# Masking by GpSimd's select in the second self attention, with reordered turns and merged latent and feature maps

## The chip, the cores and the metric

The kernel runs on one core of a Trainium2 chip. The metric is the device time of one execution in microseconds (us); lower is better. Engines are called by their rows in the profile: PE (TensorE; PEld is its weight load), DVE (VectorE), ACT (ScalarE), POOL (GpSimd) and SP, whose queue carries the transfers.

## The reference, cut to what matters

A decoder of two layers works on 8 batches of 128 tokens by 256 features. Each sublayer adds its output to its input and normalises the sum. In order:

1. `attn0`: self attention with 16 pairs of heads, softmax of `attn1 - lam * attn2`.
2. `xattn0`: cross attention to a context of 128 tokens.
3. `mla0`: causal attention with keys, queries and values from a latent of 64 + 64 columns and rotary parts, then a router and a mixture of 8 experts (`moe0`).
4. `attn1`: causal attention without softmax:

```
q = layer_norm(q * gamma + beta);  k = layer_norm(k * gamma + beta)     # over 16 features of a head
attn = (q @ k.T / 4) ** 2, zero above the diagonal
out  = (attn @ v / (sum(attn) + eps)) @ Wo.T
```

5. A readout of the context (`xattn1`) and a mixture of 65 experts (`moe1`).

## The kernel before, in words

Each attention stage is a pipeline of turns, one batch to a turn. `walk` calls the `turn` function of every engine with the batch in progress (`now`), the one behind it (`before`), the one ahead (`after`) and the one two behind (`old`); the order of the calls in `turn` is the order in the engine's queue. An engine works its queue strictly in order, and engines wait for each other by semaphores, which `wait` computes from a phase, a step and a batch. The stages `attn0`, `xattn0` and `mla0` follow each other without a break (24 turns); `attn1` is a walk of its own (8 turns), in which PE and ACT use the functions `maps`. The expert stages are loops over blocks of weights.

In a softmax turn PE writes the 16 heads' scores into the PSUM tile `S` (4 banks, `scores_of`), DVE takes row maxima (`maxima`, into `mxp`), PE transposes them (`maxima_t`, line 1453), DVE folds them into the queries (`moved`), PE computes the scores again, transposed (`scores_t`), and ACT writes their exponentials into `PT` in two halves (`weigh`, line 636). PE then forms the outputs from `PT` (`weighted`, tile `OB`), ACT copies them (`OU`), PE transposes (line 1485), DVE divides (`O`), PE transposes again (line 1494), a copy makes `OT`, PE projects into `OB`, and DVE adds the input and normalises (`d2`: `z`, `bst`, `bag`, `bve`; POOL computes `rstd` as a power; DVE's `x_out` at line 1055 writes `X`).

In `mla0` the input of a batch is first scaled by an inverse root mean square: ACT squares (line 524), DVE and POOL make `rms` (lines 862, 454), ACT writes `xcur` (line 531), PE transposes it (line 1312) and multiplies by `wm_lat` (latent), `wm_kx` and `wm_kr` (rotary keys), `wm_up` and `wm_qr`. The router of a batch (`rtT` on ACT, line 667; `xm` on DVE; the low part `HTl` on POOL, line 465) runs two turns behind its attention.

In `attn1` PE writes queries and keys of a batch into bank `T[0]` (`w_qk`, 128x512). DVE computes the feature map in seven instructions (lines 917 to 934), with a square and a root by ACT between them (648, 653). PE transposes the result (`y`, line 1424), ACT makes `mv` and `stat` of it, PE writes scores to `S`; DVE multiplies each half by a triangle of ones into the SBUF tile `SM` (`masked`, line 999), and ACT squares `SM` into `PT` (line 632).

Of the kernel before, what the change touches and what calls it, by code (L numbers as in the profile page):

```python
# [76 lines left out]
def build(nc, t_in, out):  # L77
# [8 lines left out]
    MLA0 = Phase("mla0", dict(soft, rms_e=1, rms_p=1, xc0=1, xcur=1, lat_ps=1, lat_sb=1, rot_ps=1, qk_ps=1, rope_a=1, rope_b=1,  # L86
# [4 lines left out]
    ATTN1 = Phase("attn1", dict(attn, **norm, fm_g=1, fm_b=1, fm_s=1, fm_c=1, fm_q=1, fm_v=1, fm_e=1, fm_p=1, fm_r=1, fm_y=1, yt_ps=1,  # L91
# [8 lines left out]
    with ctx:  # L100
# [101 lines left out]
        QUADS = [slice(32 * g, 32 * g + 32) for g in range(4)]  # L202
        ident = CONST[:, C_ID:C_ID + P]
# [7 lines left out]
        s_mk, s_mk2 = sem("s_mk"), sem("s_mk2")  # L211
        s_init, s_pinit, s_lam, s_lame, s_lamp = sem("s_init"), sem("s_pinit"), sem("s_lam"), sem("s_lame"), sem("s_lamp")
# [199 lines left out]
        def walk(turn, eng, start=None, rule=None, experts=None, last=None, early=None, readout=None):  # L412
# [3 lines left out]
            for name, chain in (("moe0", [ATTN0, XATTN0, MLA0]), ("moe1", [ATTN1])):  # L416
# [4 lines left out]
                for n in range(-1, len(seq) + 2):  # L421
# [17 lines left out]
        def _(pool):  # L439
# [52 lines left out]
            def turn(now, before, after, old):  # L492
# [17 lines left out]
        def _(act):  # L510
# [50 lines left out]
            def k_pairs(ph, i):  # L561

                if ph is ATTN0:
                    wait(act, ph, "k_ps", i, 1)
                    wait(act, ph, "st_ps", i - 1)
                    head_pairs_and_one(i, t0[:, KC:2 * KC, :])
                if ph is MLA0:
# [11 lines left out]

            def q_stat(ph, i):  # L580

                wait(act, ph, "q_ps", i, 1)
                wait(act, ph, "st_ps", i - 1)
                if i == 0:
                    act.wait_ge(s_lam, 4)
                    act.activation(lam[:, 2:4], lam[:, 0:2], ACT.Exp).then_inc(s_lame, 1)
                    act.wait_ge(s_lam, 6)
                act.activation(stat[:, i % 2, :, :], t0[:, 0:KC, :], ACT.Copy, scale=qscale[:, 0:1]).then_inc(sems["qk_a"], 1)  # L588
# [134 lines left out]
            def maps(now, before, after):  # L723

                if after:
                    x_t(*after)
                if now:
                    y(*now)
                if before:
                    weigh(*before, 1)  # L730
                if before and not now:
                    first_group()
                if before:
                    outputs(*before)
                if after:
                    values(*after)
                    map_square(*after)
                if before:
                    o_t(*before)
                if now:  # L740
                    weigh(*now, 0)
                if after:
                    map_root(*after)

            def turn(now, before, after, old):
                if ATTN1 in [t_[0] for t_ in (now, before, after) if t_]:
                    maps(now, before, after)
                    return
                nxt = after[0] if after else None
                if nxt is MLA0:  # L750
                    square(*after)
                if now:
                    values(*now)
                if nxt is MLA0:
                    scaled(*after)
                if nxt in (ATTN0, XATTN0):
# [3 lines left out]
                if nxt is MLA0:  # L760
                    x_t(*after)
                    latent(*after)
                if nxt is XATTN0:
                    context_features(*after)
                if after:
# [3 lines left out]
                if now:  # L769
                    weigh(*now, 0)  # L770
                if router(old):
# [63 lines left out]
        def _(dve):  # L835
# [37 lines left out]
            def rope(ph, i):  # L873

                for s, tb, cc, dst in ((1, t1, C_SIN, rope2), (0, t0, C_COS, rope1)):
                    wait(dve, ph, "qk_ps" if s == 0 else "rot_ps", i, 1)
                    dve.tensor_tensor(dst[:, :, :], tb, CONST[:, cc:cc + P].unsqueeze(1).to_broadcast([P, 2 * KC, P]),
                                      ALU.mult).then_inc(sems["rope_a" if s == 0 else "rope_b"], 1)

                wait(dve, ph, "rope_a", i, 1)  # L880
# [3 lines left out]
                dve.tensor_tensor(raw[:, :, :], rope1[:, KC:2 * KC, :], rope2[:, KC:2 * KC, :], ALU.add).then_inc(sems["k_sb"], 1)  # L884
                dve.tensor_tensor(stat[:, i % 2, :, :], rope1[:, 0:KC, :], rope2[:, 0:KC, :], ALU.add).then_inc(sems["q_sb"], 1)
# [15 lines left out]
            def feature_map(ph, i, part):  # L901
# [6 lines left out]
                def g(c_):  # L908
                    return R["gb"][:, c_ * HD:c_ * HD + HD].unsqueeze(1).to_broadcast([P, 2 * NH, HD])

                def per_head(k):
                    return fms[:, k, :].unsqueeze(2).to_broadcast([P, 2 * NH, HD])
                if part == 0:
# [3 lines left out]
                    dve.tensor_tensor(fm1[:, :, :], src, g(0), ALU.mult).then_inc(sems["fm_g"], 1)  # L917
                    wait(dve, ph, "fm_g", i, 1)
                    dve.tensor_tensor(fm2[:, :, :], fm1[:, :, :], g(1), ALU.add).then_inc(sems["fm_b"], 1)
                    wait(dve, ph, "fm_b", i, 1)  # L920
                    dve.tensor_reduce(fms[:, 0, :], fm2[:, :, :], AX_X, ALU.add).then_inc(sems["fm_s"], 1)
                    wait(dve, ph, "fm_s", i, 1)
                    dve.scalar_tensor_tensor(fm1[:, :, :], in0=per_head(0), scalar=-1.0 / HD, in1=fm2[:, :, :],
                                             op0=ALU.mult, op1=ALU.add).then_inc(sems["fm_c"], 1)
# [5 lines left out]
                if part == 2:  # L930
# [3 lines left out]
                    dve.tensor_tensor(fm1[:, :, :], fm1[:, :, :], per_head(0), ALU.mult).then_inc(sems["fm_y"], 1)  # L934

# [58 lines left out]
            def masked(ph, i, h):  # L994

                hs = slice(8 * h, 8 * h + 8)
                wait(dve, ph, "s_ps", i, h + 1)
                wait(dve, ph, "exp", i)
                dve.tensor_tensor(SM[:, hs, :], S[:, 1024 * h:1024 * h + 1024].rearrange("p (h t) -> p h t", h=8),  # L999
                                  tri.unsqueeze(1).to_broadcast([P, 8, P]), ALU.mult).then_inc(sems["sub"], 1)  # L1000

# [11 lines left out]
            def maxima_t(ph, i):  # L1013
# [7 lines left out]
                ins.then_inc(sems["mt_sb"], 1)  # L1021

# [152 lines left out]
            def turn(now, before, after, old):  # L1175
# [697 lines left out]
```

## Time and profile before

| what | value |
|---|---|
| median of 3 runs (lowest to highest) | 823.27 us (820.54 to 824.15) |
| the profiled execution's own time | 820.19 us |
| its span in the trace | 818.4 us |
| busy over the span | PE 87%, DVE 66%, ACT 41%, POOL 6% |
| granted clock of PE, mean | 0.963 |

The span begins with the first instruction and ends with the last; 1.8 us of the profiled execution lie outside it. Stages by the trace: `attn0` to about 86 us, `xattn0` to 168, `mla0` to 285, `moe0` to 375, `attn1` to 486, readout and `moe1` to the end.

### The profile page before, as it was taken

The page shows a single profiled execution, that of the slowest core. Times are in us where ns is not written, and L with a number is a line of the kernel's source. Part 1 is how long each engine was busy: PE and PEld are TensorE (multiplying, and loading weights), DVE is VectorE, ACT ScalarE, POOL GpSimd, SP SyncE. Part 2 cuts the span into 40 slices and gives each one's busy share as a digit, 9 for nine tenths or more (in the row PEclk, how much of TensorE's full clock was granted, in tenths as well). Part 3 has the DMA queues.
Part 4 walks back from the last instruction along what each step waited for, and adds up shares of the span by engine and source line. Part 5 has one row for each costly group of instructions (what it writes and reads, how often), then busy time and mean ns, then how long its engine had stood idle before and what let it go on. Part 6 is the DMA issues. An engine that isn't in the chain of part 4 may idle for free.

```text
span 818.4 us, 15885 instructions
## 1 busy us (share of the span) xinstructions
PE 712.0 (87%) x5756; PEld 574.6 (70%) x5756; DVE 542.0 (66%) x1090; ACT 331.6 (41%) x627; POOL 46.7 (6%) x94
## 2 busy tenths in 40 slices
PE   6888899978898879995777776599999999999995
PEld 5666778866676648883444454388888888888884
DVE  2455556655656558768788648377777777777776
ACT  2444455653435334332454443133333333333341
POOL 0000111110112120000000001000000000000000
PEclk9999999999999999997899879799999999999998
DMA  8400000000000004311000000333434333343421
GB/s 294 158 2 2 2 2 2 2 2 1 2 2 1 2 2 135 120 41 38 1 1 1 1 1 0 81 95 110 115 92 132 90 116 108 97 127 90 124 81 52
DMA packets 19792, 47.57 MB, mean 58 GB/s; under 512 B 3029, under 2 KB 7253, under 8 KB 19742
## 3 DMA queue, kind: packets, MB, share of 16 engines
q1 hardware_dynamic: 19742, 46.89, 18.9%
q8 instruction: 33, 0.54, 0.3%
q14 instruction: 17, 0.14, 0.1%
HBM read 45.53 MB, written 1.35 MB: 57 GB/s over the span
## 4 chain that ended last, share of the span: by engine, by line
PE 69%; DVE 15%; ACT 6%; issue 6%; POOL 2%; DMA 1%; SPq 0%; DVEq 0%; ACTq 0%; POOLq 0%
PE T L1289 23%; PE S L1289 20%; PE OB L1289 11%; PE M L1289 10%; PE OB L1485 2%; DVE mxp L1009 2%; DVE SM L999 1%; PE S L1453 1%; ACT PT L632 1%; POOL rstd L454 1%; DVE X L1151 1%; ACT PT L636 1%; ACT mv L576 1%; PE M L1312 1%; PE T L1424 1%
## 5 line engine op out<-in xcount | busy, mean ns | idle before, releaser
L1289 PE MATMUL S<-blkl,hidh 128*128 128x256 f32 x328 | 93.8, 286 | 11.0 <-DVE hidl L1139 11.0
L710 ACT ACTIVATE hidh<-PT 128x512 fp32r<-128x512 f32 x82 | 51.9, 633 | 120.0 <-DVE PT L1134 120.0
L1289 PE MATMUL S<-blkh,hidh 128*128 128x256 f32 x328 | 93.3, 284 | 0.0
L1289 PE MATMUL S<-blkh,hidl 128*128 128x256 f32 x328 | 93.2, 284 | 0.0
L716 ACT ACTIVATE SM<-T 128x512 f32<-128x512 f32 x82 | 49.0, 598 | 100.0 <-PE T L1289 100.0
L1289 PEld LDWEIGHTS S<-blkl,hidh 128*128 128x128 f32 x328 | 62.9, 192 | 15.6 <-ACT hidh L710 12.1
L1009 DVE TENSOR_REDUCE mxp<-S 128x8 f32<-128x1024 f32 x48 | 56.5, 1220 | 23.6 <-PE S L1289 23.6
L1123 DVE SCALAR_TENSOR_TENSOR SM<-M,PR 128x512 f32<-128x512 f32 x40 | 27.7, 692 | 63.9 <-PE T L1289 51.6
L1289 PEld LDWEIGHTS S<-blkh,hidh 128*128 128x128 f32 x328 | 63.3, 193 | 3.4
L1289 PE MATMUL T<-HTl,blkh 128*128 128x512 f32 x164 | 65.6, 400 | 0.0
L1289 PE MATMUL T<-HTh,blkh 128*128 128x512 f32 x164 | 65.6, 400 | 0.0
L1289 PE MATMUL T<-HTh,blkl 128*128 128x512 f32 x164 | 65.5, 399 | 0.0
L1289 PEld LDWEIGHTS S<-blkh,hidl 128*128 128x128 f32 x328 | 63.3, 193 | 0.0
L1130 DVE TENSOR_TENSOR PT<-SM 128x512 f32<-128x512 f32 x82 | 56.7, 692 | 5.6 <-ACT SM L716 2.8
L1139 DVE TENSOR_TENSOR hidl<-PT 128x512 fp32r<-128x512 f32 x82 | 56.8, 692 | 2.8
L636 ACT ACTIVATE PT<-S 128x1024 f32<-128x1024 f32 x48 | 47.0, 1017 | 22.7 <-PE S L1289 22.6
L1123 DVE SCALAR_TENSOR_TENSOR SM<-OB,PR 128x512 f32<-128x512 f32 x40 | 27.7, 692 | 26.5 <-PE T L1289 26.5
L1289 PE MATMUL S<-mv,stat 32*128 32x256 f32 x512 | 38.4, 415 | 7.2 <-ACT stat L588 4.9
L1101 DVE TENSOR_TENSOR blkl<-blk,blkm 128x768 fp32r<-128x768 f32 x41 | 39.0, 952 | 0.1
L1289 PE MATMUL M<-HTl,blkh 128*128 128x512 f32 x82 | 34.3, 418 | 4.5 <-issue 4.5
L1289 PE MATMUL OB<-PT,VA 128*32 128x128 f32 x1024 | 35.4, 280 | 2.5 <-ACT PT L632 2.1
L1289 PEld LDWEIGHTS S<-mv,stat 32*128 32x128 f32 x512 | 24.5, 191 | 18.5 <-issue 17.8
(253 smaller groups left out, 1481.2 us busy)
## 6 DMA issues: line engine op xcount, KB each, us to landing
PR<-route_w SPq DMA_DIRECT2D x66, 256.0 KB, 3.8
blk<-in_blocks SPq DMA_DIRECT2D x41, 384.0 KB, 4.0
PR<-route_w SPq DMA_DIRECT2D x7, 512.0 KB, 3.8
CTXT<-in_ctxT SPq DMA_DIRECT2D x1, 1024.0 KB, 9.2
CTX<-in_ctx SPq DMA_DIRECT2D x1, 1024.0 KB, 11.0
out<-X SPq DMA_DIRECT2D x4, 256.0 KB, 2.2
X<-in_x SPq DMA_DIRECT2D x1, 768.0 KB, 7.5
w_qk<-in_w_qk SPq DMA_DIRECT2D x2, 256.0 KB, 4.0
```

The source lines that it names most:

```text
L454: pool.tensor_tensor(out_, in_, neghalf[:, 0:n], ALU.pow).then_inc(sems[s_out_], 1)
L576: ins = act.activation(mv[:, i % 2, c_, r_, :], t0[:, KC + c_, :], ACT.Identity, bias=col(KBM + 2 * c_ + r_), scale=CONST[:, C_MASK + r_:C ...
L636: act.activation(PT[:, hs, :], S[:, 1024 * h:1024 * h + 1024].rearrange("p (h t) -> p h t", h=8), ACT.Exp, scale=1.0 if ph is ATTN0 else 0 ...
L710: act.activation(hidh[half][:, :], hidm[half][:, :], ACT.Copy).then_inc(s_hh, 1)
L716: act.activation(sil[half][:, :], T[half][:, :], ACT.Silu).then_inc(s_sil, 1)
L1009: dve.tensor_reduce(mxp[:, :, 2 * h:2 * h + 2, :].rearrange("p c g (r z) -> p g c r z", z=HD)[:, :, :, :, 0], S[:, 1024 * h:1024 * h + 102 ...
L1101: dve.tensor_tensor(blkl[slot][:, :], blk[slot][:, :], blkm[:, :], ALU.subtract).then_inc(s_bl, 1)
L1123: dve.scalar_tensor_tensor(hid0[half][:, :], in0=ub[half][:, :], scalar=m["scale"], in1=wb[slot][:, 512 * half:512 * half + 512], op0=ALU. ...
L1130: dve.tensor_tensor(hid[half][:, :], hid0[half][:, :], sil[half][:, :], ALU.mult).then_inc(s_hid, 1)
L1139: dve.tensor_tensor(hidl[half][:, :], hid[half][:, :], hidm[half][:, :], ALU.subtract).then_inc(s_hl, 1)
L1289: return pe.matmul(out_, lhsT, rhs, start=start, stop=stop, **kw)
L1485: ins = pe.transpose(OB[:, P * q:P * q + P], OU[:, P * q:P * q + P], ident)
```

## The change

It has five parts. (1) `walk` starts a turn earlier and also hands out the batch two ahead (`far`) and the one three behind (`older`). (2) In `attn0` the scaling of the queries (`q_stat`) goes from ACT to DVE, and DVE's `x_out` of `old` stands behind the maxima instead of ahead of them. (3) In `mla0` the square, `rms` and `xcur` are made for `far`; PE's sixteen 128-wide products of the keys (`keys`) stand ahead of the transposed maxima, the products with the latent use its 64 rows alone, the two exponentials stand together ahead of the router's copies on ACT, and the router's logits come a turn later. (4) In `attn1` the map's gain and mean are folded into the weights once (`centred`, six steps in the first turns of `xattn0`), so that three of DVE's seven instructions go; input transposes are made for `far`. (5) In `attn1` ACT squares straight from `S` into `PT`, and POOL writes zeros above the diagonal of `PT` in place (`affine_select`, 128x1024, twice a batch), for which PE's `weighted` waits.

```
     for n in range(-2, len(seq) + 2):
-        turn(batch(n), batch(n - 1), batch(n + 1), batch(n - 2))
+        turn(batch(n), batch(n - 1), batch(n + 1), batch(n - 2), batch(n + 2), batch(n - 3))
...
+def masked(ph, i, h):
+    wait(pool, ph, "exp", i, h + 1)
+    pool.affine_select(PT[:, hs, :], PT[:, hs, :], [[0, 8], [1, P]], ALU.is_ge, 0.0, base=0,
+                       channel_multiplier=-1).then_inc(sems["sub"], 1)
 def turn(now, before, after, old, far, older):
-    if after and after[0] is MLA0:
-        a0(*after)
+    if now and now[0] is ATTN1:
+        masked(*now, 0)
+        masked(*now, 1)
...
     if router(old):
         low(*router(old))
+    if far and far[0] is MLA0:
+        a0(*far)
     if before:
         d2(*before)
...
     if ph is ATTN1:
-        wait(act, ph, "sub", i, h + 1)
+        wait(act, ph, "s_ps", i, h + 1)
         wait(act, ph, "o_ps", i)
-        act.activation(PT[:, hs, :], SM[:, hs, :], ACT.Square, scale=0.25).then_inc(sems["exp"], 1)
+        act.activation(PT[:, hs, :], S[:, 1024 * h:1024 * h + 1024].rearrange("p (h t) -> p h t", h=8), ACT.Square,
+                       scale=0.25).then_inc(sems["exp"], 1)
...
     if now:
         weigh(*now, 0)
+        weigh(*now, 1)
     if router(old):
         router_xt(*router(old))
-    if now:
-        weigh(*now, 1)
-    if router(old):
         high(*router(old))
-    if nxt is ATTN0:
-        q_stat(*after)
+    if ahead:
+        scaled(*far)
...
-        dve.tensor_tensor(fm1[:, :, :], src, g(0), ALU.mult).then_inc(sems["fm_g"], 1)
-        dve.tensor_tensor(fm2[:, :, :], fm1[:, :, :], g(1), ALU.add).then_inc(sems["fm_b"], 1)
-        dve.tensor_reduce(fms[:, 0, :], fm2[:, :, :], AX_X, ALU.add).then_inc(sems["fm_s"], 1)
-        dve.scalar_tensor_tensor(fm1[:, :, :], in0=per_head(0), scalar=-1.0 / HD, in1=fm2[:, :, :],
-                                 op0=ALU.mult, op1=ALU.add).then_inc(sems["fm_c"], 1)
+        dve.tensor_tensor(fm1[:, :, :], src, per_dim(1), ALU.add).then_inc(sems["fm_c"], 1)
...
+def centred(step):
+    k = step // 3
+    w = W["w1_qk"][:, 512 * k:512 * k + 512].rearrange("p (h d) -> p h d", d=HD)
...
+    if step % 3 == 0:
+        dve.tensor_tensor(fm1[:, :, :], w, per_dim(0), ALU.mult).then_inc(s_gain, 1)
+    if step % 3 == 1:
+        dve.tensor_reduce(fms[:, 0, :], fm1[:, :, :], AX_X, ALU.add).then_inc(s_sum, 1)
+    if step % 3 == 2:
+        dve.scalar_tensor_tensor(w, in0=per_head(0), scalar=-1.0 / HD, in1=fm1[:, :, :],
+                                 op0=ALU.mult, op1=ALU.add).then_inc(s_fold, 1)
...
+def q_stat(ph, i):
+    wait(dve, ph, "q_ps", i, 1)
+    dve.tensor_scalar(stat[:, i % 2, :, :], t0[:, 0:KC, :], qscale[:, 0:1], None, ALU.mult).then_inc(sems["qk_a"], 1)
...
-    if old and "x_out" in old[0].fires:
-        x_out(*old)
...
     if now:
         maxima(*now)
+    if before and router(older):
+        logits(*router(older))
+    if old and "x_out" in old[0].fires:
+        x_out(*old)
+    if now:
         maxima_t(*now)
...
+    if now and now[0] is XATTN0 and now[1] < 3 * KC:
+        centred(now[1])
...
+def keys(ph, i):
+    for part, w in enumerate((wv("wm_kx"), wv("wm_kr"))):
+        for c_ in range(KC):
+            for k in range(KC):
+                mm(t0[:, KC * part + c_, :], w[:, k, c_ * P:c_ * P + P], xT[:, k, :],
+                   start=(part == c_ == k == 0), stop=False, skip_group_check=True)
...
-    wait(pe, ph, "exp", i, 2)
+    wait(pe, ph, "sub" if ph is ATTN1 else "exp", i, 2)
...
     if after:
         f1(*after)
+        keys(*after)
     if now:
         maxima_t(*now)
```

Three places show how the queues change; in each pair the first fence is the kernel before, the second the changed one.

DVE in a turn of `attn0`, from the normalisation of one batch to the next batch's division:

```order
L1064 SCALAR_TENSOR_TENSOR z<-OB,X 128x256
L1045 BN_STATS bst<-z 128x6
L1048 BN_AGGR bag<-bst 128x2
L1050 TENSOR_SCALAR bve<-bag 128x1
L1055 TENSOR_SCALAR X<-z,bag,rstd 128x256
L1009 TENSOR_REDUCE mxp<-S 128x2x2x2 x2
L1018 SCALAR_TENSOR_TENSOR moved<-S,CONST,stat 128x2x128 x2
L1032 RECIPROCAL rec<-OB 128x16
```

```order
L1042 TENSOR_SCALAR stat<-T,qscale 128x256
L1085 SCALAR_TENSOR_TENSOR z<-OB,X 128x256
L1066 BN_STATS bst<-z 128x6
L1069 BN_AGGR bag<-bst 128x2
L1071 TENSOR_SCALAR bve<-bag 128x1
L1022 TENSOR_REDUCE mxp<-S 128x2x2x2 x2
L1076 TENSOR_SCALAR X<-z,bag,rstd 128x256
L1031 SCALAR_TENSOR_TENSOR moved<-S,CONST,stat 128x2x128 x2
```

The write of `X`, which waits for POOL's `rstd`, moves from ahead of the maxima to behind them, and the scaling of the queries (`stat`) is new on this engine.

PE in a turn of `mla0`, from the scores to the second scores (`scores_t`, tile `S` from `moved`):

```order
L1289 MATMUL S<-mv,stat 128x256 x8
L1289 MATMUL OB<-PT,VA 32x128 x16
L1312 MATMUL M<-CONST,xcur 128x128 x2
L1289 MATMUL M<-xT,wm_lat 128x128 x2
L1453 MATMUL S<-CONST,mxp 128x128 x2
L1485 MATMUL OB<-CONST,OU 128x128 x4
L1289 MATMUL T<-xT,wm_kr 128x128 x4
L1289 MATMUL T<-latT,wm_qr 128x128 x2
```

```order
L1316 MATMUL S<-mv,stat 128x256 x8
L1316 MATMUL T<-w_rt,rtT 128x8 x2
L1339 MATMUL M<-CONST,xcur 128x128 x2
L1316 MATMUL OB<-PT,VA 32x128 x16
L1316 MATMUL M<-xT,wm_lat 128x128 x2
L1316 MATMUL T<-xT,wm_kx 128x128 x4
L1316 MATMUL T<-xT,wm_kr 128x128 x4
L1492 MATMUL S<-CONST,mxp 128x128 x2
L1528 MATMUL OB<-CONST,OU 128x128 x4
```

The transposes of `mxp` now stand behind all products of the keys, and the transposes of `xcur` ahead of `weighted` (`OB<-PT,VA`).

ACT in a turn of `attn1`, from the copies of `y` (`mv`, `stat`) to the next input transpose:

```order
L549 ACTIVATE mv<-T,CONST 128x2x128 x2
L624 ACTIVATE stat<-T 128x256
L632 ACTIVATE PT<-SM 128x1024
L643 ACTIVATE OU<-OB 128x512
L617 ACTIVATE VA<-M 128x16x16
L648 ACTIVATE fm<-fm 128x512
L658 ACTIVATE OT<-OB 128x256
L653 ACTIVATE fms<-fms 128x32
L544 ACTIVATE xT<-M 128x256
```

```order
L562 ACTIVATE mv<-T,CONST 128x2x128 x2
L630 ACTIVATE stat<-T 128x256
L655 ACTIVATE fm<-fm 128x512
L650 ACTIVATE OU<-OB 128x512
L660 ACTIVATE fms<-fms 128x32
L638 ACTIVATE PT<-S 128x1024
L623 ACTIVATE VA<-M 128x16x16
L665 ACTIVATE OT<-OB 128x256
L557 ACTIVATE xT<-M 128x256
```

Both squares of a batch (`PT<-S`) now fall into its own turn and read PSUM; before, the second one fell into the next turn and read `SM`.

## Rows read from the trace of the kernel before

**Rows 1.** Stretches: window, length, busy (instructions) of PE PEld DVE ACT POOL, clock, DMA, GB/s

```profile
170.00:285.00 115.00, 97.93 (x1146) 74.18 (x1146) 67.75 (x149) 47.65 (x109) 15.38 (x26) 1.00 0.01 2
...
397.70:464.00 66.30, 50.79 (x434) 32.29 (x434) 53.71 (x104) 32.62 (x65) 2.76 (x5) 0.92 0.01 1
```

**Rows 2.** Timeline of an `attn0` turn: start, us, engine, line, what, [idle before, releaser]

```profile
43.38 1.15 PE L1289 MATMUL S<-mv,stat 32*128 32x256 f32 x16 [0.34 <-ACT stat L588]
44.41 0.15 DVE L1050 TENSOR_SCALAR bve<-bag 128x1 f32<-128x1 f32 x1
45.25 0.41 DVE L1055 TENSOR_SCALAR X<-z,bag,rstd 128x256 f32<-128x256 f32 x1 [0.68 <-POOL rstd L454]
45.58 2.35 DVE L1009 TENSOR_REDUCE mxp<-S 128x8 f32<-128x1024 f32 x2
47.98 0.44 PE L1453 MATMUL S<-CONST,mxp 128*128 128x128 f32 x2 [0.99 <-DVE mxp L1009]
...
53.29 1.15 PE L1289 MATMUL S<-mv,stat 32*128 32x256 f32 x16 [0.34 <-ACT stat L588]
```

**Rows 3.** Timeline of the turn from `attn0` to `xattn0`, POOL and DVE

```profile
85.20 0.73 POOL L474 TENSOR_TENSOR X<-X,row_bv 128x256 f32<-128x256 f32 x1
85.27 0.81 DVE L1055 TENSOR_SCALAR X<-z,bag,rstd 128x256 f32<-128x256 f32 x1 [0.67 <-POOL rstd L454]
```

**Rows 4.** Timeline of a turn of `mla0`

```profile
232.70 1.02 ACT L636 ACTIVATE PT<-S 128x1024 f32<-128x1024 f32 x1
...
236.23 0.55 POOL L454 TENSOR_TENSOR rms<-rms,neghalf 128x1 f32<-128x1 f32 x1
...
236.93 0.51 ACT L531 ACTIVATE xcur<-X,rms 128x256 f32<-128x256 f32 x1 [2.23 <-POOL rms L454]
...
239.19 0.38 PE L1453 MATMUL S<-CONST,mxp 128*128 128x128 f32 x2
...
239.85 1.06 PE L1289 MATMUL T<-xT,wm_kr 128*128 128x128 f32 x8
...
246.26 0.61 ACT L667 ACTIVATE rtT<-T,cols 128x128 f32<-128x128 f32 x2
...
246.76 1.02 ACT L636 ACTIVATE PT<-S 128x1024 f32<-128x1024 f32 x1
...
247.38 0.73 POOL L465 TENSOR_TENSOR HTl<-rtT,xm 128x256 fp32r<-128x256 f32 x1 [10.59 <-DVE xm L892]
```

**Rows 5.** DVE's groups in five turns of `attn1`: busy us, mean ns

```profile
L999 DVE TENSOR_TENSOR SM<-S,CONST 128x1024 f32<-128x1024 f32 x10 | 12.2, 1216 | 0.0
L919 DVE TENSOR_TENSOR fm<-fm,row_gb 128x512 f32<-128x512 f32 x5 | 3.5, 693 | 0.2
```

**Rows 6.** Timeline of `attn1`: the second turn's start, a middle turn, the end

```profile
397.72 0.66 PE L1424 MATMUL T<-CONST,fm 128*128 128x128 f32 x4 [3.47 <-DVE fm L934]
...
415.71 0.44 PE L1494 MATMUL OB<-CONST,O 128*128 128x128 f32 x2 [1.02 <-DVE O L1035]
...
419.65 1.88 PE L1289 MATMUL T<-w_qk,xT 128*128 128x512 f32 x4
...
423.34 1.15 PE L1289 MATMUL S<-mv,stat 32*128 32x256 f32 x16
...
430.48 3.35 PE L1289 MATMUL T<-w_qk,xT 128*128 128x512 f32 x4
...
462.76 0.69 DVE L934 TENSOR_TENSOR fm<-fm,fms 128x512 f32<-128x512 f32 x1
...
478.30 0.58 ACT L643 ACTIVATE OU<-OB 128x512 f32<-128x512 f32 x1
```

**Rows 7.** POOL's groups over the whole span

```profile
L465 POOL TENSOR_TENSOR HTl<-rtT,xm 128x256 fp32r<-128x256 f32 x8 | 5.8, 731 | 65.1 <-DVE xm L892 65.1
...
L489 POOL TENSOR_TENSOR rstd<-bve,neghalf 128x4 f32<-128x4 f32 x4 | 4.0, 1010 | 383.5 <-DVE bve L1163 383.5
L442 POOL MEMSET VA<- 128x480 f32 x1 | 0.5, 497 | 0.0
```

More of the change, by code:

```diff
@@ L740, in maps, with turn @@
                 if now:
[L741 to L747, printed above, removed]
+                    weigh(*now, 1)
+                if far:
+                    x_t(*far)
+            def turn(now, before, after, old, far, older):
+                if ATTN1 in [t_[0] for t_ in (now, before, after, far) if t_]:
+                    maps(now, before, after, far)
                     return
-                nxt = after[0] if after else None
-                if nxt is MLA0:
-                    square(*after)
+                nxt, ahead = after[0] if after else None, far and far[0] is MLA0
                 if now:
                     values(*now)
-                if nxt is MLA0:
-                    scaled(*after)
-                if nxt in (ATTN0, XATTN0):
+                if after:
                     x_t(*after)
@@ L764, in turn @@
                     context_features(*after)
+                if ahead:
+                    square(*far)
                 if after:
@@ L1192, in turn @@
                     return
-                if after:
-                    a0(*after)
                 if now:
                     maxima(*now)
+                if before and router(older):
+                    logits(*router(older))
+                if old and "x_out" in old[0].fires:
+                    x_out(*old)
+                if now:
                     maxima_t(*now)
@@ L1201, in turn @@
                     rope(*after)
+                if far and far[0] is MLA0:
+                    a0(*far)
                 if before and before[0] is not XATTN0:
                     o_t(*before)
+                if after and after[0] is ATTN0:
+                    q_stat(*after)
                 if router(old):
@@ L1207, in turn @@
                     d2(*before)
-                if router(old):
+                if router(old) and not now:
                     logits(*router(old))
@@ L1623, in logits, with maps @@
                 over_k(T[1][:, 256:256 + E0], lambda k: rtT[:, k, :], lambda k: w[:, k, :]).then_inc(sems["lg_ps"], 1)
-            def maps(now, before, after):
-                if after:
-                    a0(*after)
+            def maps(now, before, after, far):
                 if now:
@@ L1638, in maps, with turn @@
                     outputs(*before)
+                if after:
+                    v(*after)
+                if before:
                     o_t(*before)
+                if far:
+                    a0(*far)
+                if before:
                     project(*before)
-            def turn(now, before, after, old):
-                if ATTN1 in [t_[0] for t_ in (now, before, after) if t_]:
-                    maps(now, before, after)
+            def turn(now, before, after, old, far, older):
+                if ATTN1 in [t_[0] for t_ in (now, before, after, far) if t_]:
+                    maps(now, before, after, far)
                     return
-                rt, late = router(old), after and after[0] is MLA0
+                rt = router(old)
                 if now:
                     scores_of(*now)
-                if after and not late:
+                if before and router(older):
+                    logits(*router(older))
+                if after:
                     a0(*after)
@@ L1672, in turn @@
                     project(*before)
-                if rt:
+                if rt and not now:
                     logits(*rt)
```

152 lines of the change are left out of this document (82 added, 70 removed).

## The prediction

> **What bounds the kernel now.** I read the windows by stage first, then one turn of each stage in the timeline, then the groups of DVE and POOL. In `mla0` PE is busy for 97.93 of 115 us at full clock, so there a turn is a chain through PE's queue. In the middle of `attn1` it is DVE: 53.71 of 66.30 us, with a granted clock of PE of 0.92 [rows 1]. The experts keep their code, and I leave them alone. So the gain must come from turns, and I take each stage's turn apart. (A difference under 0.5%, some 4 us, is about what a measurement of this kernel can't tell from no change.)
>
> **`attn0`.** The scores of a turn start at 43.38, the next at 53.29: 9.91 us a turn. The first scores run for 1.15, so half of `S` could be read from about 44.55. But DVE, after `bve` ends at 44.56, waits for POOL's power before it may write `X` at 45.25, and the maxima start at 45.58. Behind them PE's transposes waited 0.99 at 47.98 [rows 2]. With `x_out` behind the maxima these start at about 44.57: 1.01 earlier, and PE is ready for them. `x_out` itself then fits between the maxima and `moved`, where DVE waits for PE anyway. The 0.34 us that the scores waited for ACT's `stat` [rows 2] also goes, since DVE can scale the queries while ACT does the exponentials; but then `d2`, which starts at the same place as before, is the next to be late, so it adds nothing. So 1.0 us in each of 7 turns. In the last of them `x_out` took 0.81 instead of 0.41, beside an addition of POOL [rows 2, 3], which adds 0.4. Together -7.4. If `d2` slips behind the new `stat` by its half microsecond, -4 remains; nothing in the rows makes it a loss.
>
> **`xattn0`.** The six folding steps of `centred` are of the map's kind, 0.69 us for 128x512 [rows 5]. They stand at the end of DVE's turn, where an `x_out` of 0.41 moved away, so DVE's queue ahead of the next maxima grows by 0.3 in six turns. I cost them at nothing, since PE's products of the next batch run there; uncovered they cost 6 x 0.3, 2 us.
>
> **`mla0`.** The loop runs from the end of one batch's exponentials to the next: 246.76 - 232.70 = 14.06 us [rows 4]. Before, the router's copy of 0.61 stood between the two exponentials; it leaves the loop, worth 0.5. The products of the keys, which stood behind the transposes of the maxima at 239.19 (5.5 after the loop's start at 233.72), now stand ahead of them. They are two groups like the 1.06 of `wm_kr` [rows 4], some 1.8 us without the overlap. What starts them is `xcur`, now made for `far`, but as the last work of ACT's turn, and POOL makes its `rms` behind the low part of the router. Counting from the loop's start: router copy 0.6; POOL's low part starts 1.12 after that copy's start, as at 247.38 against 246.26, and takes 0.73, so it ends at 1.85; the power 0.55, at 2.4; `xcur` starts 0.70 after the power's start and takes 0.51, at 3.05 [rows 4]. The values' copy, the transposes, `weighted`, the latent and 1.8 of keys take another 4.0 on PE, and the maxima's transposes start at 7.05 instead of 5.5. From there the new chain is shorter: the rotary products are two on DVE behind one another, and no products of keys stand on PE, so I get 6.85 to the end instead of 8.6. Sum 13.9, a gain of 0.15 a turn: the square has moved out and the wait for POOL has come back. In the first three turns no router stands ahead, and `xcur` is early; there I take 0.4 to 1.6 a turn. Together -4. Bounds: 0, if the wait for POOL grows a little more, and -8, if `xcur` comes in time always (1.0 a turn).
>
> **`attn1`.** From the second turn at 397.72 to the eighth (its map ends at 463.45) there are six turns: 10.96 a turn [rows 6]. Removed from DVE are two masks of 1.22 and three of the map's instructions of 0.69 [rows 5]: 4.5 of some 8.9 busy us. DVE stops being the bound, and I walk the new turn from the first product of queries and keys (0). In the old order the scores start 3.69 later, with the values (1.0) between [rows 6]; without these 2.7. The bias add ends at 2.75, ACT's square at 3.4, its copy `OU` at 3.95, the root at 4.57, the first square of scores (1.02, the price of an exponential of the same 128x1024 from PSUM [rows 4]) at 5.55, the values at 5.95. The outputs' transposes, DVE's division and the next transposes take 1.7, as between the rows before 415.71, so `OT` ends at 6.5, the second square at 7.5, the input copy for `far` at 7.85, and the next products start at 8.0. ACT's queue is the next bound.
>
> POOL decides whether 8.0 holds. No row shows a select. **Its price** lies between a memset, 497 ns for 480 columns [rows 7], which makes 1.06 for 1024, and four times the two-input 731 ns for 256, 2.92. It reads one tile and writes one, so I take 1.5, nearer the memset. The first select starts at 5.73, right when DVE must do the map's last product (two SBUF inputs). Rows 3 show what happens: a DVE write that takes 0.41 alone ran for 0.81 until POOL's instruction had ended at 85.93. So the product ends 0.55 after the select, and a turn is about 6.75 + price once the price is over 1.3: 8.25 at 1.5, 9.7 at 2.92. The second select has until the next `weighted` (9.7) and hides up to 2.0.
>
> The Trainium skill speaks against such a use: "GPSIMD Engine Reference", Engine selection, sends elementwise work to VectorE, about twice as fast for two inputs, though it calls one input roughly line rate. By its 1.03 cycles an element for compare and select at 1.2 GHz (its Performance versus the Vector engine and pitfalls sections) the select would be an estimated 0.9 us, a turn 8.0 and the sum 2 us lower. Its Specifications section says that GpSimd shares its SBUF interfaces with VectorE for two-input instructions; rows 3 agree.
>
> So 7 turns x 2.7 = 19; the fill before the first turn loses three map instructions, 2.1; the drain, from the eighth `y` (463.5) to the last `OU` at 478.30 [rows 6], 14.8, is by the same walk about 10.6: -4.2. Together -25.3.
>
> **Sum.** 7.4 + 4 + 25.3 = 36.7 from the profiled execution's own 820.2 makes 783.5. The other runs stand up to 4 above that execution and the median 3.1; I add 1.5 and forecast **785 us**.
>
> **Rivals.**
> 1. The select costs what two-input work costs, 2.92: the turn is 9.7, 7 x 1.45 = 10 more, and the drain 1.4 more: 796. For it: every POOL row of 256 elements is near 0.7. Chance 0.17.
> 2. PE's clock falls in `attn1` as it did before: there the products of queries and keys took 3.35 instead of 1.88 in some turns [rows 6]. If it does so in every turn, 7 x 1.5: 795. Against it: the new turn leaves PE less idle time, and `mla0` kept 1.00 at 85% busy [rows 1]. Chance 0.12.
> 3. DVE's gain is hidden: another wait (ACT's queue, `x_out` behind POOL) holds the turn of `attn1` at 10.5 or so, and only `attn0`, `mla0`, fill and drain gain: 785 + 16 = 801 to 808. Chance 0.06.
> 4. On the other side: the select works element by element in software. A power shows that POOL can be like that: 1010 ns for four columns, where an addition takes 731 for 256 [rows 7]. Then both selects of a turn lie in one loop (scores, squares, select, select, `weighted`): 3.3 + 2 x price. It decides from a price of 5.1 on, where a turn of 13.5 eats all other gains and 4 us more; at 6 us the turns cost 7 x 4.3 = 30 more than before against 13 gained elsewhere: 838. Against it: a select needs no iteration, and at the addition's rate it stays under 3. Chance 0.04. The Trainium skill ("GPSIMD Engine Reference", Performance versus the Vector engine) gives data-dependent branches about 12 cycles an element: an estimate of 10 us a select, and some 900 us in all; no row here shows such a branch.
>
> **How the numbers follow.** The forecast's own case, 777 to 791 (select 1.06 to 2.0, `mla0` 0 to -8), has 0.55; something better, below 777, 0.06. The range of 8 in 10 takes in rivals 1 and 2 and the bounds of `attn0` and `mla0`: 775 to 800. Slower by over 0.5% is rival 4 alone, 0.04; within 0.5%, a price of 4 to 5 us, 0.01; faster 0.95.
>
> **What would show it.** In the changed profile: selects of 1.0 to 2.0 us on POOL, some 8.2 us from `y` to `y` in `attn1`, with ACT's row nearly without gaps; the maxima of `attn0` without the write of `X` ahead of them, 8.9 us apart; in `mla0` ACT's `xcur` idle behind POOL's power and turns near 13.9. The prediction is wrong if a select takes over 3 us, if the map's last product isn't held by the select, or if PE's clock in `attn1` stays low.

## The result, and the profile after

The changed kernel took 783.82 us (median of 4 runs, 782.88 to 786.38), the kernel before beside it 821.9 (4 runs, 816.93 to 824.15): a ratio of 0.955, 95% interval 0.950 to 0.960. The forecast was 785 us. The profiled execution took 783.8 us with a span of 782.1; before it was 818.4, so 36.3 us are to be found.

Marks that stand in both traces show where. Between two marks only one stage can have gained or lost. In `attn1` the fill is the time from the first input transpose to the first `y`, the drain that from the eighth `y` to the last `OU`:

| mark (start, us) | before | after | difference so far | this stage |
|---|---|---|---|---|
| first maxima of `xattn0` | 97.68 | 90.62 | -7.06 | `attn0` -7.1 |
| last maxima of `xattn0` | 168.12 | 161.06 | -7.06 | `xattn0` 0.0 |
| last maxima of `mla0` | 278.20 | 269.32 | -8.88 | `mla0` -1.8 |
| first input transpose of `attn1` | 375.42 | 367.28 | -8.14 | router's end and `moe0` +0.7 |
| first `y` | 386.78 | 376.47 | -10.31 | fill -2.2 |
| eighth `y` | 463.51 | 432.64 | -30.87 | seven turns -20.6 |
| last `OU` | 478.30 | 442.62 | -35.68 | drain -4.8 |
| end of the span | 818.4 | 782.1 | -36.3 | readout, `moe1` -0.6 |

The windows of the changed kernel, with the columns of [rows 1]; the second pair are short stretches of the first two turns of `mla0`:

```profile
161.00:270.00 109.00, 92.45 (x1122) 68.56 (x1122) 63.49 (x144) 48.09 (x108) 15.71 (x25) 0.97 0.01 2
...
171.50:175.20 3.70, 3.70 (x22) 1.81 (x22) 0.19 (x1) 0.42 (x2) 0.00 (x0) 0.56 0.00 0
...
185.50:189.50 4.00, 3.96 (x22) 1.85 (x22) 0.18 (x1) 0.57 (x2) 0.00 (x0) 0.57 0.00 0
...
384.70:424.70 40.00, 38.30 (x362) 24.27 (x361) 26.29 (x60) 27.21 (x57) 13.86 (x15) 1.00 0.01 1
```

In `attn1` DVE was busy for 53.71 of 66.30 us before [rows 1]; now it is 26.29 of 40.00, and PE is busy for 38.30. In `mla0` the mean clock has dropped to 0.97, and the two short stretches show where: there it is 0.56 and 0.57, near the lower of its two levels.

The timeline of a turn of `attn0`, which answers to [rows 2]:

```profile
42.14 1.15 PE L1316 MATMUL S<-mv,stat 32*128 32x256 f32 x16
...
43.49 0.15 DVE L1071 TENSOR_SCALAR bve<-bag 128x1 f32<-128x1 f32 x1
43.57 2.36 DVE L1022 TENSOR_REDUCE mxp<-S 128x8 f32<-128x1024 f32 x2
...
45.84 0.41 DVE L1076 TENSOR_SCALAR X<-z,bag,rstd 128x256 f32<-128x256 f32 x1
45.98 0.44 PE L1492 MATMUL S<-CONST,mxp 128*128 128x128 f32 x2 [0.23 <-DVE mxp L1022]
...
50.98 1.15 PE L1316 MATMUL S<-mv,stat 32*128 32x256 f32 x16
```

The maxima follow `bve` at once, `X` is written behind them without a wait, and PE waits 0.23 for them where it waited 0.99. From scores to scores it is 8.84 us, before 9.91.

The timeline of a turn of `attn1` (`y` at the first row, the next `y` at the last), which answers to [rows 6]:

```profile
408.99 0.60 PE L1463 MATMUL T<-CONST,fm 128*128 128x128 f32 x4
409.04 1.09 POOL L499 TENSOR_SCALAR_AFFINE_SELECT PT<-PT 128x1024 f32<-128x1024 f32 x1 [0.86 <-ACT PT L638]
...
411.24 1.08 PE L1316 MATMUL OB<-PT,VA 128*32 128x128 f32 x32
...
414.98 1.09 POOL L499 TENSOR_SCALAR_AFFINE_SELECT PT<-PT 128x1024 f32<-128x1024 f32 x1 [3.67 <-ACT PT L638]
...
415.23 1.38 DVE L928 TENSOR_TENSOR fm<-fm,fms 128x512 f32<-128x512 f32 x1
...
415.91 1.13 PE L1316 MATMUL OB<-w_o,OT 128*128 128x256 f32 x4
...
416.88 0.60 PE L1463 MATMUL T<-CONST,fm 128*128 128x128 f32 x4
```

The select takes 1.09 (the price taken was 1.5). The map's last product, 0.69 alone [rows 6], runs for 1.38, until 0.54 after the select: it is held, as in [rows 3]. But `y` starts 0.27 after the product ends, as the projection ahead of it in PE's queue runs out. The second select ends at 410.13, 1.1 before `weighted`. So at this price neither select sets the turn of 7.89; PE's queue does, as it reads: none of PE's rows in this turn shows a wait.

The timeline of the first turn of `mla0`, from the second scores to the next maxima:

```profile
166.51 1.17 PE L1316 MATMUL S<-moved,mv 32*128 32x128 f32 x32
...
168.34 1.09 ACT L569 ACTIVATE mv<-raw,CONST 128x256 f32<-128x256 f32 x2 [4.58 <-DVE raw L890]
...
169.34 1.91 ACT L643 ACTIVATE PT<-S 128x1024 f32<-128x1024 f32 x2
...
171.50 1.45 PE L1316 MATMUL S<-negb,identb 128*128 128x512 bf16 x4 [3.82 <-ACT PT L643]
...
172.88 2.09 PE L1316 MATMUL S<-mv,stat 32*128 32x256 f32 x16
...
175.01 2.36 DVE L1022 TENSOR_REDUCE mxp<-S 128x8 f32<-128x1024 f32 x2 [4.98 <-PE S L1316]
```

PE stands still for 3.82, then the causal bias (PE's product that puts the mask into `S`) takes 1.45 and the scores 2.09, where they take 1.02 and 1.15 in later turns. The eight turns up to the last maxima are 13.95, 14.31, 12.45, 12.67 and four of 13.72; before they were 13.29, 13.11, 13.11, 14.35, 14.02, 14.06 and twice 14.07.

The wait for POOL that was forecast stands in a steady turn of `mla0` [rows 4]:

```profile
212.97 0.73 POOL L467 TENSOR_TENSOR HTl<-rtT,xm 128x256 fp32r<-128x256 f32 x1 [11.56 <-DVE xm L898]
...
213.66 0.73 POOL L456 TENSOR_TENSOR rms<-rms,neghalf 128x1 f32<-128x1 f32 x1
...
214.53 0.51 ACT L544 ACTIVATE xcur<-X,rms 128x256 f32<-128x256 f32 x1 [1.20 <-POOL rms L456]
...
215.41 0.41 PE L1339 MATMUL M<-CONST,xcur 128*128 128x128 f32 x2 [0.67 <-ACT xcur L544]
```

### The profile page after: what moved, and what is told of

The parts are those of the page before. It is cut to its first block, busy times and chain, and to the rows that moved or that the text cites. A ratio compares the mean times of both kernels' runs of the same rounds, so it can differ in the third digit from the quotient of the medians.

```text
span 782.1 us, 15872 instructions
## 1 busy us (share of the span) xinstructions
PE 698.7 (89%) x5756; PEld 564.2 (72%) x5756; DVE 517.4 (66%) x1066; ACT 327.9 (42%) x619; POOL 65.4 (8%) x110
## 4 chain that ended last, share of the span: by engine, by line
PE 53%; DVE 7%; ACT 3%; issue 2%; POOL 0%; DVEq 0%; ACTq 0%; POOLq 0%
PE S L1316 17%; PE T L1316 17%; PE OB L1316 10%; PE M L1316 8%; DVE X L1172 1%; PE OB L1528 1%; DVE bst L1179 1%; PE OB L1537 1%; DVE O L1056 1%; ACT PR L786 0%; PE T L1463 0%; ACT PT L643 0%; DVE PT L1151 0%; DVE hidl L1160 0%; ACT OT L665 0%
## 5 line engine op out<-in xcount | busy, mean ns | idle before, releaser
L1155 DVE TENSOR_SCALAR PT<-PT 128x512 int32<-128x512 int32 x82 | 35.0, 427 | 2.8
L1316 PEld LDWEIGHTS T<-HTh,blkl 128*128 128x128 f32 x164 | 31.3, 191 | 7.4
## 6 DMA issues: line engine op xcount, KB each, us to landing
CTX<-in_ctx SPq DMA_DIRECT2D x1, 1024.0 KB, 11.8
```

Source lines behind the costliest of these rows:

```text
L1155: dve.tensor_scalar(hidm[half][:, :].bitcast(I32), hid[half][:, :].bitcast(I32), HIGH, None, ALU.bitwise_and).then_inc(s_hm, 1)
L1316: return pe.matmul(out_, lhsT, rhs, start=start, stop=stop, **kw)
```

## The experiments

All start from the changed kernel. Times of whole runs spread over 3 to 9 us within one kernel; the first maxima alone start anywhere from 13.85 to 16.15 in kernels whose `attn0` is the same. So each experiment is read by its turns, and by the time only where it is clear. Steady turns repeat to 0.03 us. The first two of `mla0` don't: in seven traces in which nothing was changed that they use, they take 13.44 to 14.22 and 13.84 to 14.32, together 27.8 to 28.3.

**`mult_first`: a dearer mask for the first half.**

```
+if h == 0:
+    pool.tensor_tensor(PT[:, hs, :], PT[:, hs, :], tri.unsqueeze(1).to_broadcast([P, 8, P]), ALU.mult)
+    return
 pool.affine_select(...)
```

> The changed kernel with POOL's first select of a turn in attn1 replaced by a two-input multiplication with the triangle, which by the prediction's bound takes some 2.9 us instead of 1.09; the second half keeps its select. Theory (a POOL instruction holds the map's last product, whose two inputs are in SBUF): the multiplication ends near 17.9 where the select ended at 16.1, the product ends 0.55 later, and the next y starts 1.6 later: turns of 9.4 to 9.5 instead of 7.9, 7 x 1.6 and 0.6 in the drain, 795 to 796 us. Rival (the product isn't held, it merely waits for ACT's root): the second select still ends before the next weighted is due, turns stay 7.9 and the time within 1 us of 783.8.

Measured: 791.85 us (785.12 to 793.95), ratio 0.964 (0.961 to 0.967); turns of 9.01. From its timeline:

```profile
414.86 2.35 POOL L500 TENSOR_TENSOR PT<-PT,CONST 128x1024 f32<-128x1024 f32 x1 [4.15 <-ACT PT L642]
...
415.11 2.66 DVE L932 TENSOR_TENSOR fm<-fm,fms 128x512 f32<-128x512 f32 x1
...
417.17 1.55 POOL L503 TENSOR_SCALAR_AFFINE_SELECT PT<-PT 128x1024 f32<-128x1024 f32 x1
...
417.82 0.66 PE L1467 MATMUL T<-CONST,fm 128*128 128x128 f32 x4 [0.91 <-DVE fm L932]
```

The multiplication takes 2.35, not 2.9; the product ends 0.56 after it, and `y` waits 0.91 for the product. The prediction's rule, 6.75 + price, gives 9.10. The select that follows takes 1.55 instead of 1.09: it started while the product still ran, so the hold works both ways.

**`mult_first_psum`: the same mask, the product no longer with two SBUF inputs.**

```
-dve.tensor_tensor(fm1[:, :, :], src, per_dim(1), ALU.add)
+dve.tensor_tensor(src, src, per_dim(1), ALU.add)             # src: T[0] in PSUM
...
-dve.tensor_tensor(fm1[:, :, :], fm1[:, :, :], per_head(0), ALU.mult)
+dve.tensor_tensor(fm1[:, :, :], src, per_head(0), ALU.mult)
```

ACT's square then reads `T[0]` too, and PE's next products into `T[0]` wait for the map's last product.

> The kernel of mult_first, but the map's sum stays in the PSUM bank T[0], so that the last product reads one operand from PSUM and one from SBUF. Theory (the hold is that of the SBUF port, for two SBUF inputs): the product runs beside the 2.9 us multiplication in its own 0.69, the turn falls back to 7.9 and the time to 784 to 786 us. Rival (the longer POOL instruction delays the turn in another way, through weighted or ACT): it stays near 795.

Measured: 783.96 us (780.92 to 789.75), ratio 0.952 (0.949 to 0.956); turns of 7.89. Beside the same multiplication the product now takes its 0.69:

```profile
416.55 2.36 POOL L500 TENSOR_TENSOR PT<-PT,CONST 128x1024 f32<-128x1024 f32 x1 [3.65 <-ACT PT L642]
...
416.82 0.69 DVE L932 TENSOR_TENSOR fm<-T,fms 128x512 f32<-128x512 f32 x1
```

The hold is that of two SBUF inputs, and it made the 1.1 us a turn; the next experiment shows that the edit by itself leaves the turn as it was. The Trainium skill ("SBUF — State Buffer", Who interferes with whom) says that a DVE instruction with two SBUF inputs contends with a GpSimd instruction that reads SBUF, and calls the shared port pair an exclusive lock. These two traces agree: 2.66 against 0.69 for the product.

**`psum_map`: the select kept, the product not held.** The edit is that of `mult_first_psum` without the multiplication.

> The changed kernel, select kept in both halves, with the map's sum in PSUM as in mult_first_psum. The prediction let the turn be 6.75 plus the select's price, which is 7.84 at the measured 1.09; by that rule a product that isn't held (0.69 instead of 1.38) would save up to 0.6 a turn, 4 us: 779.5. Theory from the trace after: y starts when the projection ahead of it in PE's queue ends, which is 0.2 after the held product; PE is busy for 38.3 of 40 us, so the turn stays at 7.9 and the time within 1.5 us of 783.8.

Measured: 784.3 us (778.52 to 786.21), ratio 0.952 (0.948 to 0.957); the product takes 0.69, the turns are 7.89 as before. At 1.09 the hold costs no time, and the floor of the turn isn't the select.

**`mask_dve`: part 5 alone undone.**

```
-masked(*now, 0); masked(*now, 1)                              # POOL
...
+dve.tensor_tensor(SM[:, hs, :], S[...], tri..., ALU.mult)     # ahead of divided, behind feature_map(2)
...
-act.activation(PT[:, hs, :], S[...], ACT.Square, scale=0.25)
+act.activation(PT[:, hs, :], SM[:, hs, :], ACT.Square, scale=0.25)
```

> The changed kernel with the mask of attn1 back on DVE (two multiplications of 1.22 a turn from S into SM, squares read SM, no select): part 5 of the change alone is undone, the map's three instructions stay out. Theory: the first mask stands ahead of the division in DVE's queue and the projection comes 1.2 to 1.4 later, so turns of 9.1 to 9.3, 8 to 10 us in seven turns and 2 in the drain: 793 to 796 us. Rival (PE is the bound of the turn and DVE has the 2.4 us to spare, so the select buys nothing): 783 to 785.

Measured: 797.47 us (794.29 to 803.11), ratio 0.972 (0.968 to 0.976); turns of 9.80, drain 12.22 instead of 9.98. So part 5 is worth 1.9 a turn against masks placed like this in DVE's queue. The size was missed by 0.6 a turn: besides the later division, ACT's input copy for the batch two ahead stands behind the second square, and the products wait 1.00 for it:

```profile
413.66 1.06 ACT L635 ACTIVATE PT<-SM 128x1024 f32<-128x1024 f32 x1 [1.24 <-DVE SM L1017]
...
414.63 0.37 ACT L554 ACTIVATE xT<-M 128x256 f32<-128x256 f32 x1
...
415.04 1.98 PE L1325 MATMUL T<-w_qk,xT 128*128 128x512 f32 x4 [1.00 <-ACT xT L554]
```

**`x_out_first`: the write of `X` back ahead of the maxima** (DVE's `turn`).

```
+if old and "x_out" in old[0].fires:
+    x_out(*old)
 if now:
     maxima(*now)
 if before and router(older):
     logits(*router(older))
-if old and "x_out" in old[0].fires:
-    x_out(*old)
```

> The changed kernel with DVE's x_out back ahead of the maxima in all softmax turns; the scaling of the queries stays on DVE. Theory (the write of X waits for POOL's power and delays the maxima by 1.0): turns of attn0 of 9.8 to 9.9 instead of 8.84, 7 us in seven turns, some 791 us; xattn0 at 9.77 a turn as before. Rival (the queries' scaling, moved off ACT, gave the turn, x_out nothing): turns stay at 8.84 and the time at 784.

Measured: 789.95 us (784.29 to 791.88), ratio 0.960 (0.954 to 0.966). The five middle turns of `attn0` are 9.89 to 9.92 and the last 10.30, as before the change; `xattn0` stays at 9.77. With the scaling of the queries still on DVE the old turn is back in full: that edit alone gives nothing. Whether the moved write needs it was not run.

**`warm` and `warm_short`: PE kept busy in the first two turns of `mla0`.**

```
+if after and after[0] is MLA0 and after[1] < 2:
+    wait(pe, MLA0, "rope_b", after[1], 1)
+    for _ in range((12, 9)[after[1]]):            # warm_short: (6, 4)
+        mm(T[0][:, 0:D], ident, CONST[:, 0:D])
```

> The changed kernel with work of no use for PE in the first two turns of mla0: 12 and 9 products of 128x256 into bank T[0], behind the second scores, where PE idles for 3.8 and 2.7 us until ACT's exponentials end. Theory (in these two turns the granted clock fell to 0.56 behind the idle time, so that the causal bias and the scores took 1.45 to 1.83 and 2.0 to 2.1 instead of 1.02 and 1.15): the clock stays at 1.00, the turns fall from 13.95 and 14.31 to some 12.5 and 12.7, the time by 3 us to 781. Rival (the long bias and scores have another cause, as ACT's exponentials reading S beside them): no change, or 0.5 later by the products added.

> The kernel of warm with 6 and 4 products in place of 12 and 9, as one took 0.45 us there, so that they end before the exponentials do. Theory (the clock, which fell behind the idle time of PE, cost 1.4 and 1.6 in the first two turns of mla0): the bias follows the exponentials at once, at full clock, and the turns are 12.5 and 12.7 instead of 13.95 and 14.31; 3 us. Rival (what was gained in warm by the clock came from something else): 14 a turn as in warm.

`warm`: 781.17 us (776.08 to 784.11), ratio 0.949 (0.943 to 0.955); turns of 14.19 and 13.65. Clock 1.00, bias 1.03, scores 1.15, but the products ran for 5.45 us and the bias had to wait for them. `warm_short`: 778.9 us (777.5 to 783.91), ratio 0.948 (0.944 to 0.952); turns of 12.61 and 12.46:

```profile
164.29 2.86 PE L1316 MATMUL T<-CONST 128*128 128x256 f32 x12 [0.15 <-DVE rope L882]
167.98 1.02 PE L1316 MATMUL S<-negb,identb 128*128 128x512 bf16 x4 [0.83 <-ACT PT L643]
168.94 1.15 PE L1316 MATMUL S<-mv,stat 32*128 32x256 f32 x16
```

Work of no use saves 1.34 + 1.85 = 3.2 us against the changed kernel (2.7 against the shortest pair of these turns in a kernel without it): the lower clock behind PE's idle time cost that much.

**`rms_first`: POOL's power ahead of the router's low part,** and ACT's `xcur` ahead of the router's copies.

```
+if far and far[0] is MLA0: a0(*far)          # POOL
 if router(old): low(*router(old))
-if far and far[0] is MLA0: a0(*far)
...
+if ahead: scaled(*far)                       # ACT
 if router(old): router_xt(*router(old)); high(*router(old))
-if ahead: scaled(*far)
```

> The changed kernel with POOL's power of the batch two ahead in front of the router's low part, and ACT's xcur in front of the router's copies, in mla0. Theory (the prediction's chain: router copy, low part, power, xcur, on which PE waits 0.67 in each turn with a router): turns 4 to 8 fall from 13.72 to 13.0 to 13.1, five turns, 3 us in all: 781. Rival (PE's queue is the bound of the turn, 11.9 of 14 us busy, and the wait moves to another place, as the logits that wait for the later router copy): 13.7 a turn, no change.

Measured: 778.33 us (776.87 to 783.09), ratio 0.949 (0.944 to 0.955). Turns 5 to 7 are 12.9 and the eighth 12.5 instead of 13.72, the fourth 13.07 instead of 12.67: 3.3 us less. So the chain over POOL set the steady turn. The two edits ran together; what each gives alone is not shown.

**`exp_rms` and `exp_bias`: the exponentials ahead of `mv`,** with the edit of `rms_first`. The first lines are ACT's; the others, PE's, are in `exp_bias` alone.

```
-if after: k_pairs(*after)
+if after and nxt is not MLA0: k_pairs(*after)
 if now: weigh(*now, 0); weigh(*now, 1)
+if nxt is MLA0: k_pairs(*after)
...
-wait(pe, ph, "mv_sb", i, 1)
-wait(pe, ph, "q_sb" if ph is MLA0 else "qk_a", i, 1)
 wait(pe, ph, "exp", i)
...
 mm(S[:, 512 * g:512 * g + 512], identb[:, :], negb..., stop=False)
+wait(pe, ph, "mv_sb", i, 1)
+wait(pe, ph, "q_sb" if ph is MLA0 else "qk_a", i, 1)
```

> rms_first, and ACT's two exponentials ahead of its copies mv of the next batch in mla0, which waited for DVE's rotary sums. Theory (the causal bias waits for the exponentials to leave S, not for mv): in steady turns 0.5 off again, 12.5 to 12.6; in the first two the exponentials start 1.6 earlier, PE idles 2.2 instead of 3.8, its clock stays up, and the turns are 11.0 to 11.5: 12 us in all, some 772. Rival (mv, now behind the exponentials, makes the scores as late as before): within 1 us of rms_first.

> The kernel of exp_rms with PE's causal bias ahead of its wait for mv and stat, in which it stood though it reads neither. Theory (in exp_rms the bias, and behind it the scores, waited for mv, 1.7 to 3.0 us a turn): the bias runs beside mv, steady turns fall from 13.4 to 12.4, below the 12.9 of rms_first, the first two to 11 to 11.8: 770 to 773 us. Rival (mv, late behind the exponentials, holds the scores themselves): 12.9 or more a turn, no better than rms_first.

`exp_rms`: 786.29 us (784.26 to 789.52), ratio 0.958 (0.953 to 0.963). The theory failed, by the rival's mechanism: the bias, with the scores behind it, stood behind the wait for `mv`. The rival's size (within 1 us of `rms_first`) failed too: `mla0` is 2.7 longer than there and the median 8.0 higher. The first two bias rows:

```profile
168.01 1.04 PE L1318 MATMUL S<-negb,identb 128*128 128x512 bf16 x4 [3.03 <-ACT mv L569]
...
179.64 1.08 ACT L569 ACTIVATE mv<-raw,CONST 128x256 f32<-128x256 f32 x2
...
180.78 1.89 PE L1318 MATMUL S<-negb,identb 128*128 128x512 bf16 x4 [3.03 <-ACT mv L569]
```

`exp_bias`: 780.69 us (779.38 to 784.21), ratio 0.950 (0.947 to 0.953); turns of 12.37, 13.44, 12.01, 13.67, three of 13.01 and 12.62. The bias runs beside `mv` now, but steady turns are no better than the 12.9 of `rms_first`: the theory failed again, and the rival's "mv holds the scores" is only part of it. By the trace, what the earlier scores gain is lost behind them, where the transposes of `xcur` need the bank that ACT's copy `VA` reads, and that copy stands behind the router's `HTh`; no run moved `VA`. The first two turns missed their 11 to 11.8 in another way: the clock fell there again, to 0.57 and 0.53, though PE had waited for 2.06 instead of 3.82 and 2.74. The rows of the first bias, and of a steady turn:

```profile
167.50 1.89 PE L1318 MATMUL S<-negb,identb 128*128 128x512 bf16 x4 [2.06 <-ACT PT L643]
...
221.80 0.42 ACT L681 ACTIVATE HTh<-xm 128x256 fp32r<-128x256 f32 x1 [0.44 <-DVE xm L900]
...
222.12 0.36 ACT L623 ACTIVATE VA<-M 128x256 f32<-128x256 f32 x1
222.59 0.41 PE L1341 MATMUL M<-CONST,xcur 128*128 128x128 f32 x2 [0.41 <-issue]
```

**`combo`: two pieces of PE's work into its idle time,** on top of `exp_bias`.

```
-early_o = before and now and now[0] is MLA0
+early_o = False
...
-mm(M[:, 256:512], latT[LO, :], up[LO, 2, :]).then_inc(sems["v_ps"], 1)                  # f2
+mm(M[:, 256:512], latT[LO, :], wv("wm_up", 3)[LO, 2, :]).then_inc(sems["v_ps"], 1)      # f3
```

> The kernel of exp_bias with PE's product of the values and its transposes of O moved behind the second scores in mla0, where PE waits for the exponentials. Theory (PE's queue bounds the turn; 0.25 and 0.3 us of its work go into its idle time): 0.5 a turn off exp_bias, some 12.0 a turn and 3 to 4 us in all: 767 to 770. Rival (the late copy of O or of the values delays the projection or weighted): as exp_bias, or slower.

Measured: 778.33 us (775.26 to 778.6), ratio 0.944 (0.942 to 0.947); steady turns 12.80, 0.2 off instead of 0.5, with PE busy for 58.52 of 60 us, far from the 767 to 770 expected. The first two turns are at the lower clock here too (0.58 and 0.54, behind waits of 1.43; turns of 12.33 and 13.43). In the changed kernel the product of the values (220.39 and 220.61) ran beside the queries' (220.40 and 220.62), on the other 64 rows; moved, it takes 0.70 alone and the queries' four their old 0.61.

**`best`: what the experiments point to,** on top of `exp_bias`.

```
-early_o = before and now and now[0] is MLA0
+early_o = False
...
-if before and router(older): logits(*router(older))      # PE, behind scores_of
 if after: a0(*after)
 if before: weighted(*before)
+if before and router(older): logits(*router(older))
...
+if now and 2 <= now[1] <= 3: read_mask(now[1] - 2)       # DVE, attn1, behind d2
+if now and now[1] == NB - 1: read_mask(2)
```

The three products of no use in each of the first two turns of `mla0` stand as in `warm`.

> A version meant to beat both kernels: exp_bias, with the transposes of O behind the second scores (as in combo, whose product of the values stays where it was), PE's router logits behind weighted instead of ahead of xcur's transposes, three products of no use in each of the first two turns of mla0, and DVE's three instructions on the readout's mask (2.6 us, ahead of the first map of attn1) moved into DVE's idle time in turns 3, 4 and 8 of attn1. Theory (PE's idle time behind the exponentials and its clock are what mla0 still has to give; the fill of attn1 waits for the mask's instructions): turns of mla0 of 12.3, 12.0, 11.8, 13 and then 12.3, 9 us less than in the changed kernel, and 2.4 less in the fill of attn1: 771 to 774. Rival (with the waits gone PE's own work of 12 us and more a turn is the bound, as in combo): turns of 12.8, 6 us less in mla0: 776.

Measured: 775.6 us (770.85 to 778.67, 6 runs), ratio 0.943 (0.938 to 0.947), the lowest median of all, though its runs and those of `combo` overlap. The first three turns of `mla0` are 10.83, 11.81 and 11.80 at full clock. The fill of `attn1` takes 6.74 us, in `combo` and in the changed kernel 9.19: the first map starts as soon as its products end, with no mask work ahead of it. But the steady turns are 13.24, worse than in `combo`:

```profile
231.91 0.37 ACT L623 ACTIVATE VA<-M 128x256 f32<-128x256 f32 x1
232.37 0.41 PE L1349 MATMUL M<-CONST,xcur 128*128 128x128 f32 x2 [0.95 <-issue]
```

The router's logits, moved behind `weighted`, had filled the wait for `VA`; now PE waits 0.95 there and computes them later. Neither theory nor rival had it. With the logits left in place, or `VA` ahead of the router's copies, it may be faster still; that wasn't tried.

## Why the prediction was right

The total came out within 1.2 us, and that is in part luck: two terms are off in opposite directions, -4 that came as -1.1 and -25.3 that came as -27.5. The mechanisms that were named for `attn0` and for the select are the ones that the traces show; the 1.5 added for the median didn't come (the profiled execution took 783.8, the median 783.82).

- **`attn0`, -7.4:** -7.1. The turn fell by 1.07, by the moved write (`x_out_first`); the scaling of the queries alone gives nothing. The last six of the seven turns fell by 7.3 (60.3 to 52.9); the first was longer in this execution, 9.86 for 9.50, and is 8.2 to 8.3 in most of the other traces, so the term moves by over 1 us from one execution to the next.
- **`xattn0`, 0:** 0.0.
- **`mla0`, -4:** measured -1.1, the router's end of +0.7 included. The steady turn was right in kind and size: `xcur` idle behind POOL's power (0.73 for the 0.55 taken), 13.72 for the forecast 13.9, and `rms_first` shows that this chain sets it. The step that failed is "in the first three turns ... 0.4 to 1.6 a turn", as it took PE's speed for given. In the first turn the way from the maxima to the next bias did get shorter, 10.4 (161.06 to 171.50) for 11.2; but PE waits longer for ACT within it (3.82 for 2.65), the clock falls behind the wait, and the first two turns are 0.7 and 1.2 slower. That filling the wait keeps the clock up is shown (`warm_short`); that its greater length is what brought the clock down is not, as the last section says. With the clock kept up (`warm_short`) the turns up to the last maxima would be 5.0 under those before, with the router's end 4.3: the term as forecast. Where the 0.7 at the router's end goes was not pursued.
- **`attn1`, -25.3:** -27.5. The price of the select was mis-sized, 1.5 for 1.09, so the turn fell to the floor: 7.89, two early ones 8.3 and 8.4, instead of 8.25. The rule above the floor held at the one price tried there: 9.01 measured and 9.10 by it at 2.35. So did the floor's size (8.0), but not its name: PE's queue (38.30 of 40.00 us busy), not ACT's, which was to be nearly without gaps and was busy for 27.21. Of the 3.07 that the turn lost, part 5 gives 1.9 (`mask_dve`); the map's three instructions and the new order share the rest, and neither was undone alone. The fill was -2.2 (forecast -2.1), the drain -4.8 (-4.2). The clock is in these gains, and the forecast's sum gave it no term: in the seven turns of the kernel before it was 0.74 to 1.00 and the one turn at 1.00 took 10.60, not 10.96; in the drain it was 0.65 before and is 1.00 after, and the same drain at 0.85 takes 11.10 (`warm`). How much of the 27.5 that is was not separated.
- **Rivals:** a price of two inputs is 2.35, not 2.92, and would have cost 1.1 a turn; a software select (rival 4) and a hidden gain (rival 3) didn't come. The clock (rival 2) was looked for in `attn1`, where it was 0.78 in the first turn and 1.00 in the middle; it fell in `mla0`, which the prediction had named as keeping 1.00.
- **Rows 3:** the DVE write that was held there has one tile as input, so it doesn't show the hold of an instruction with two SBUF inputs; `mult_first` and `mult_first_psum` do.

## What to carry to other kernels

When work moves from a full engine to an empty one, price the instruction, and then look for the one on the old engine that shares its port: here a product that read one operand from PSUM in place of SBUF made a mask of 2.35 us free. When a reorder moves PE's waits, look at what the clock does behind them, since a gain of 0.7 in the chain came back as a loss of 0.7 in the turn. And before moving work out of a queue's front, see which wait it covers.

## What the runs showed of the hardware

- An `affine_select` in place over 128x1024 took 1.09 us on POOL, a multiplication of the same tile by a broadcast tile 2.35; DVE's masks of that size from PSUM took 1.22 [rows 5].
- The hold between POOL and a DVE instruction with two SBUF inputs goes both ways: the product took 2.66 for 0.69, the select behind it 1.55 for 1.09 (`mult_first`); with one operand in PSUM the product took 0.69 beside the same multiplication (`mult_first_psum`).
- PE's granted clock fell to means of 0.56 and 0.57, close to its lower level of 1.2 GHz, after PE had waited 3.82 and 2.74 us. The length of the wait alone doesn't decide it. Behind 3.03 in `exp_rms` the bias took 1.04 in the first turn and 1.89 in the second (clock 1.00 and 0.60); in `exp_bias` the clock fell behind 2.06, in `combo` behind 1.43. The kernel before had waited for 2.65 at the same place in the first turn, and the bias still ran at full clock, as its timeline shows:

```profile
179.28 1.02 PE L1289 MATMUL S<-negb,identb 128*128 128x512 bf16 x4 [2.65 <-ACT PT L636]
```
